# FP4 feed-forward stage: another scaling, deferred token statistics, and the residual addition placed ahead of the next quantisation

### Which function is being tuned?

```python
def fp4_quant_dequant(x):                 # blocks of 16 along the last dimension
    scale = max(|block|) / 6.0
    scale = jnp.maximum(scale, 1e-12)
    xn = xb / scale
    idx = jnp.searchsorted(_MID, jnp.abs(xn))
    q = _GRID[idx] * jnp.sign(xn) * scale
def fp4_linear(x, w):
    return fp4_quant_dequant(x) @ fp4_quant_dequant(w).T
...
gate = fp4_linear(x, w_gate); y = fp4_linear(x, w_up)
h = silu(gate) * y
return fp4_linear(h, w_down)
...
x = x + _L0_ffn_ref(_layernorm(x), w_gate, w_up, w_down)
x = x + _L1_xattn_ref(_layernorm(x), ctx_1024, ctx_1024)
```

### Which lines change?

The constant that makes ties round down goes into the divisor, so quant_head multiplies by the reciprocal with a plain tensor_tensor. The scale itself is computed on GpSimd from the block maxima. In VectorE's step the former finish is split: the residual addition of tile 2n-1 stands ahead of the quantisation of 2n+2, and the statistics of both tiles stand behind the product that follows. Aggregation and copy are left out; the raw statistics of each tile stay, and the next stage combines those of all 32 tiles at its start. (In fp4_stretch, for the weights, the constant changes its form only.)

```diff
-TIES_DOWN = 1.0 - 2.0 ** -22
+TIES_DOWN = 1.0 + 2.0 ** -22
...
-def quant_head(nc, dve, src, groups, amax, scale, inv, val, unit):
+def quant_head(nc, dve, src, groups, amax, div, inv, val, unit):
 
     n = src.shape[0]
     nc.vector.tensor_reduce(amax, src, X, ALU.max, apply_absolute_value=True)
     dve.drain()
-    nc.vector.tensor_scalar(scale, amax, 1.0 / 6.0, 1e-12, ALU.mult, ALU.max)
+    nc.vector.tensor_scalar(div, amax, TIES_DOWN / 6.0, 1e-12, ALU.mult, ALU.max)
     dve.drain()
-    nc.vector.reciprocal(inv, scale)
+    nc.vector.reciprocal(inv, div)
     dve.drain()
-    nc.vector.scalar_tensor_tensor(out=val, in0=src, scalar=TIES_DOWN, in1=inv.unsqueeze(2).to_broadcast([n, groups, BLK]),
-                                   op0=ALU.mult, op1=ALU.mult)
+    nc.vector.tensor_tensor(val, src, inv.unsqueeze(2).to_broadcast([n, groups, BLK]), ALU.mult)
     dve.drain()
...
                     nc.gpsimd.tensor_tensor(x_val[:], x_tmp[:], x_unit[:], ALU.subtract)
+                    nc.gpsimd.tensor_scalar(x_scale[:], x_amax[:], 1.0 / 6.0, 1e-12, ALU.mult, ALU.max)
                     pool.drain()
...
                     nc.gpsimd.tensor_tensor(h_tmp[:], h_val[:, q], h_unit[:, q], ALU.add)
+                    nc.gpsimd.tensor_scalar(h_scale[:, q], h_amax[:, q], 1.0 / 6.0, 1e-12, ALU.mult, ALU.max)
                     pool.drain()
...
-                    quant_head(nc, dve, hgroups(h[:]), GH, h_amax[:], h_scale[:, q], h_inv[:], h_val[:, q],
+                    quant_head(nc, dve, hgroups(h[:]), GH, h_amax[:, q], h_div[:], h_inv[:], h_val[:, q],
                                h_unit[:, q]).then_inc(stretched, 1)
 
-                def finish(m):
+                def residual(m):
                     dve.wait_ge(d_done, m + 1)
                     nc.vector.tensor_tensor(row(m), ps_d[:, 0:D], row(m), ALU.add).then_inc(x2_ready, 1)
+
+                def stats_of(m):
                     dve.drain()
-                    nc.vector.bn_stats(o_stats[:], row(m))
-                    dve.drain()
-                    nc.vector.bn_aggr(o_moments[:], o_stats[:])
-                    dve.drain()
-                    nc.vector.tensor_copy(k.mv[:, bass.ds(m, 1)].rearrange("p t s -> p (t s)"), o_moments[:])
+                    nc.vector.bn_stats(k.stats2[:, bass.ds(m, 1)].rearrange("p t s -> p (t s)"), row(m))
 
                 def step(n, i, p):
+                    if has(2 * n - 1, NT):
+                        residual(2 * n - 1)
                     if has(2 * n + 2, NT):
                         quant_h(2 * n + 2, 0)
-                    if has(2 * n - 1, NT):
-                        finish(2 * n - 1)
                     if has(2 * n + 3, NT):
                         hidden(2 * n + 3, 1)
+                    if has(2 * n - 1, NT):
+                        stats_of(2 * n - 1)
                     if has(n + 3, B):
                         add(n + 3, i + 1, p + 1)
                     if has(2 * n + 3, NT):
@@ -833,14 +833,17 @@
                     if has(n + 3, B):
                         shift_of(n + 3, 1 - p)
                     if has(2 * n, NT):
-                        finish(2 * n)
+                        residual(2 * n)
                     if has(2 * n + 4, NT):
                         hidden(2 * n + 4, 0)
+                    if has(2 * n, NT):
+                        stats_of(2 * n)
                     if has(n + 3, B):
                         quant_x(n + 3, 1 - p)
 
                 steps(dve, step)
-                finish(NT - 1)
+                residual(NT - 1)
+                stats_of(NT - 1)
...
-                nc.gpsimd.tensor_scalar(spread[:], k.mv[:, :, 1], EPS, None, ALU.add)
+                pool.wait_ge(spread_ready, 1)
+                nc.gpsimd.tensor_scalar(spread[:], spread[:], 1.0 / D, EPS, ALU.mult, ALU.add)
...
-                                                k.mv[:, bass.ds(n * TT + t, 1), 0],
+                                                k.mean2[:, bass.ds(n * TT + t, 1)],
...
+                even, odd = (lambda j: k.stats2[:, :, j]), (lambda j: k.stats2[:, :, 3 + j])
+                nc.vector.tensor_tensor(between[:], even(1), odd(1), ALU.subtract)
+                nc.vector.tensor_tensor(within[:], even(2), odd(2), ALU.add)
+                nc.vector.tensor_tensor(k.mean2[:], even(1), odd(1), ALU.add)
+                dve.drain()
+                nc.vector.tensor_tensor(between[:], between[:], between[:], ALU.mult)
+                nc.vector.tensor_scalar(k.mean2[:], k.mean2[:], 0.5, None, ALU.mult)
+                dve.drain()
+                nc.vector.scalar_tensor_tensor(out=spread[:], in0=between[:], scalar=D / 4.0, in1=within[:],
+                                               op0=ALU.mult, op1=ALU.add).then_inc(spread_ready, 1)
                 nc.vector.memset(kst[KS:KM], 1.0).then_inc(consts, 1)
                 dve.wait_ge(rstd_ready, 1)
                 dve_norm(dve, 0)
```

More of the change, by code:

```diff
@@ L73, in fp4_stretch @@
     dve.drain()
-    nc.vector.tensor_scalar(inv, inv, TIES_DOWN, None, ALU.mult)
+    nc.vector.tensor_scalar(inv, inv, 1.0 / TIES_DOWN, None, ALU.mult)
     dve.drain()
@@ L610, in stage_mix_ffn @@
         xn = sb("b_xn", [P, 2, TT, D])
-        x_amax, x_scale, x_inv = (sb("b_" + n, [P, GX]) for n in ("amax", "scale", "inv"))
+        x_amax, x_div, x_scale, x_inv = (sb("b_" + n, [P, GX]) for n in ("amax", "div", "scale", "inv"))
         x_val, x_unit, x_tmp = (sb("b_" + n, [P, GX, BLK]) for n in ("val", "unit", "tmp"))
@@ L616, in stage_mix_ffn @@
         h = sb("f_h", [P, FF])
-        h_amax, h_inv = (sb("f_" + n, [P, GH]) for n in ("amax", "inv"))
+        h_div, h_inv = (sb("f_" + n, [P, GH]) for n in ("div", "inv"))
+        h_amax = sb("f_amax", [P, 2, GH])
         h_scale = sb("f_scale", [P, 2, GH])
@@ L622, in stage_mix_ffn @@
         hqT = sb("f_hqT", [P, FCH, P])
-        o_stats = sb("f_stats", [P, 6])
-        o_moments = sb("f_moments", [P, 2])
         ps_h = psum("f_ps_h", [P, 4, 512])
@@ L795, in quant_x @@
                     after(dve, xq_ready, n)
-                    quant_head(nc, dve, groups(xn[:, p]), GX, x_amax[:], x_scale[:], x_inv[:], x_val[:], x_unit[:])
+                    quant_head(nc, dve, groups(xn[:, p]), GX, x_amax[:], x_div[:], x_inv[:], x_val[:], x_unit[:])
                     dve.drain()
@@ L964, in stage_window_attention @@
         spread = sb("c_spread", [P, NT])
+        between = sb("c_between", [P, NT])
+        within = sb("c_within", [P, NT])
         cv = sb("c_cv", [P, TT, D])
@@ L987, in stage_window_attention @@
         m_view = ps_m[:, 1].bitcast(BF16)[0:3 * HH, 0:S]
-        (ld_cv, rstd_ready, q_normed, q_turned, q_hi, q_rest, q_mid, q_split, q_stored, s_done, max_done,
+        (ld_cv, spread_ready, rstd_ready, q_normed, q_turned, q_hi, q_rest, q_mid, q_split, q_stored, s_done, max_done,
          st_done, exp_done, pv_done, ot_out, to_done, o_read, x3_ready, va_ready, m_split, tm_done, tm_out, mw, consts) = (
             sem("c_" + n) for n in (
-                "ld_cv", "rstd", "q_normed", "q_turned", "q_hi", "q_rest", "q_mid", "q_split", "q_stored", "s_done", "max_done",
+                "ld_cv", "spread", "rstd", "q_normed", "q_turned", "q_hi", "q_rest", "q_mid", "q_split", "q_stored", "s_done", "max_done",
                 "st_done", "exp_done", "pv_done", "ot_out", "to_done", "o_read", "x3",
@@ L1906, in xattn_ffn @@
         k.xr = sb("x", [P, NT, D])
-        k.mv = sb("moments_x", [P, NT, 2])
+        k.stats2 = sb("stats_x2", [P, NT, 6])
+        k.mean2 = sb("mean_x2", [P, NT])
         k.neghalf = sb("neghalf", [P, NT])
```

### Where does the old version spend its time?

One profiled execution on the slowest core, in us unless ns is written; L12 is line 12 of the kernel. 1 busy time (PEld: TensorE's weight loads), 2 busy tenths in 40 slices (PEclk: granted clock), 3 DMA queues, 4 the chain that ended last, 5 costly groups with the idle time before them and its releaser, 6 DMA issues. The chain is left out here.

```text
span 1439.9 us, 24262 instructions
## 1 busy us (share of the span) xinstructions
PE 1175.5 (82%) x6422; PEld 830.9 (58%) x6423; DVE 852.6 (59%) x2033; ACT 410.6 (29%) x755; POOL 523.0 (36%) x542
## 2 busy tenths in 40 slices
PE   4888407899999988199999999997478999999960
PEld 3777204566666666055565655557476777777740
DVE  3666563888888885377677777643582222222217
ACT  1444002222222221034444444442102333332310
POOL 0555431666566655221221212110003444444420
PEclk8999758999999999579999999996558999999985
DMA  5566312110111000335545455512101111211229
GB/s 163 170 223 204 117 22 67 44 44 25 41 44 44 22 0 1 95 69 143 138 120 134 104 134 134 135 42 81 37 0 50 63 62 62 62 62 60 64 60 331
DMA packets 92149, 124.97 MB, mean 87 GB/s; under 512 B 12353, under 2 KB 73666, under 8 KB 92114
## 3 DMA queue, kind: packets, MB, share of 16 engines
q1 hardware_dynamic: 68434, 78.78, 20.8%
q0 software_dynamic: 14080, 32.92, 7.0%
q10 hardware_dynamic: 9600, 12.85, 2.9%
HBM read 86.32 MB, written 37.78 MB: 86 GB/s over the span
## 5 line engine op out<-in xcount | busy, mean ns | idle before, releaser
L1181 DVE TENSOR_REDUCE c_negmax<-c_ps_s 128x2 f32<-128x512 f32 x256 | 164.7, 684 | 59.8 <-PE c_ps_s L1277 58.1
L1788 PE MATMUL e_ps_h<-w,e_xT 128*128 x576 | 185.0, 465 | 1.5 <-ACT e_xT L1708 1.5
L1149 ACT ACTIVATE c_probs<-c_ps_t 128x1024 f32<-128x1024 f32 x128 | 131.0, 1023 | 160.5 <-PE c_ps_t L1291 160.4
L896 PE MATMUL f_ps_h<-guT,b_qT 128*128 128x352 f32 x512 | 163.3, 474 | 3.8 <-ACT b_qT L743 3.7
L1788 PEld LDWEIGHTS e_ps_h<-w,e_xT 128*128 128x128 f32 x576 | 104.8, 192 | 49.0 <-issue 3.9
L896 PEld LDWEIGHTS f_ps_h<-guT,b_qT 128*128 128x128 f32 x512 | 97.5, 195 | 58.3 <-issue 9.7
L1682 POOL DMA_INDIRECT e_x<-x3n,e_idx x72 | 69.8, 969 | 168.9 <-DVE e_idx L1748 164.0
L1304 PE MATMUL c_ps_o<-c_probs,c_va 128*32 128x256 f32 x1024 | 127.6, 386 | 0.1
L907 PE MATMUL f_ps_d<-dnT,f_hqT 128*128 128x256 f32 (+1 forms) x384 | 97.3, 396 | 19.1 <-DVE x L814 17.2
L1748 DVE COPY e_idx<-token 128x1 int32 (+1 forms) x72 | 10.9, 153 | 171.5 <-PE e_ps_x L1777 171.2
L1289 PE MATMUL c_ps_t<-c_qst,c_kst 99*128 99x256 bf16 x512 | 93.5, 276 | 16.9 <-DMA c_qst<-c_mT 10.2
(11 more groups left out here) (282 smaller groups left out, 2141.1 us busy)
## 6 DMA issues: line engine op xcount, KB each, us to landing
o_y<-expert_out SPq DMA_DIRECT2D x32, 256.0 KB, 4.7
k_parts<-a_kp POOLq DMA_DIRECT2D x16, 384.0 KB, 3.0
c_kst<-k_parts SPq DMA_DIRECT2D x32, 192.0 KB
q_parts<-c_qp SPq DMA_DIRECT2D x16, 384.0 KB, 10.0
c_qst<-q_parts SPq DMA_DIRECT2D x32, 192.0 KB
w<-in_L_ffn_w_dram ACTq DMA_DIRECT2D x8, 704.0 KB, 7.3
a_x<-in_x_dram SPq DMA_DIRECT2D x16, 256.0 KB, 3.9
a_ctx<-in_ctx_dram SPq DMA_DIRECT2D x16, 256.0 KB, 4.6
```

Source lines behind the costliest of these rows:

```text
L896: a = nc.tensor.matmul(ps_h[:, q, 0:HALF], qT[:, p, t, c], k.guT[:, c, q * HALF:(q + 1) * HALF], start=(c == 0), stop=(c == CH - 1))
L1149: nc.scalar.activation(probs[:, g % 2], ps_t[:].rearrange("p h (t s) -> p h t s", t=TT), ACT.Exp).then_inc(exp_done, 1)
L1181: nc.vector.tensor_reduce(negmax[:, h], ps_s[:, j].rearrange("p (t s) -> p t s", t=TT), X, ALU.max, negate=True).then_inc(max_done, 1)
L1788: m = nc.tensor.matmul(ps_h[:, p, q, 0:EF], xT[:, p, c], w1[:, bass.ds(off + (c * 2 * EF + q * EF), EF)], start=(c == 0), stop=(c == CH - 1))
```

### How long did it take before?

| what | value |
|---|---|
| median of three executions | 1446.03 us (1444.26 to 1450.77) |
| the profiled execution, its own time | 1441.54 us |
| its span, first to last instruction | 1439.9 us |
| busy in the span: TensorE, VectorE, GpSimd | 1175.5, 852.6, 523.0 us |
| FP4 stage, 380 to 460 us: TensorE busy | 75.24 us |
| the same, VectorE busy | 70.68 us |
| the same, GpSimd busy | 48.91 us |
| the same, ScalarE busy | 19.29 us |

### Faster or slower?

Run time went up by 0.62%.

The changed kernel took 1456.05 us, the median of six executions (1449.25 to 1458.17), against 1445.14 us (1443.4 to 1450.77) for six of the kernel before. The ratio is 1.0062, with a 95% interval of 1.0033 to 1.0092: slower by 0.6%. The forecast was 1436 us.

The account below looks back on a forecast made before the run. VectorE was taken to bound the FP4 stage. A net 0.8 us saved a batch over some 14 full batches gave -11 us, the next stage's start about +1 us: forecast 1436 us, range 1428 to 1445.

Parts of the forecast that it names:

- VectorE bounds the stage, and works through it without waiting for anybody: FP4 stage, about 237 to 578 us: VectorE never waits in a 20.58 us batch, while TensorE stands 1.16 us each.
- 1.7 us a batch is removed: VectorE, statistics' end to product: aggregation, copy and their drains go, 0.85 us a tile, 1.7 us a batch.
- The new GpSimd instructions give back about 0.4 us: Three more small GpSimd instructions a batch lengthen its run, giving back about 0.4 us at two holds.
- 0.8 us saved a batch: FP4 stage: net saving of 0.8 us, between 0.4 and 1.16, over some 14 full batches: -11 us.
- The plain product is held alike: VectorE's product filling b_val: GpSimd's work holds it 0.91 us of 1.60, and the plain product alike, so little gain.
- The residual ahead of the quantisation takes TensorE's wait away: Moving the residual addition earlier removes TensorE's wait, 13.9 us over 12 batches, but no VectorE work.
- TensorE's floor is 19.4 us a batch: FP4 stage: TensorE's limit is the 20.58 us batch less its 1.16 us wait, 19.4 us.
- The next stage begins 1 us later: Start of the next stage: six small VectorE instructions before its reciprocal root, about 6 x 0.20 = +1 us.
- The way that was named as the strongest to the other side: Holds swallow all savings; the next stage's 1 us and 32 longer GpSimd runs at 0.2 us remain: 1453 us.

### Why was the prediction wrong?

The main cause of the slowdown: the three small GpSimd instructions that the change adds to each batch lengthen GpSimd's runs over its tiles, and VectorE's scaling is held until passes of those runs are through. Added alone to the kernel before, they made it slower by 0.93% (1457.26 us against 1442.4); taken alone out of the changed kernel, they left 1439.46 us, 0.2% faster than before with an interval that just reaches no difference. With the small instructions kept but GpSimd's subtraction over each hidden tile (1.68 us) left out, and VectorE's program as in the changed kernel, it took 1429.22 us.

- **VectorE bounds the stage, and works through it without waiting for anybody: this is the step that failed.** It waits on no semaphore, but part of its busy time is a wait for GpSimd. The prediction took 0.91 us of one product (b_val) for such a hold, and counted the rest as work. Take a group's mean less what the instruction takes unheld (b_val 0.69, the product of a hidden tile, f_val, 0.89, the scale or divisor of x 0.18 and of a hidden tile 0.19, the copy of a tile's mean and variance 0.17 us) and count two hidden tiles a batch. Before, the holds are 0.91 (b_val) + 0.44 (f_val) + 0.19 (scale of x) + 0.11 (hidden scales) + 0.75 (copies) = 2.40 us of a batch of 20.50. In the changed kernel, without copies, they are 0.85 + 0.79 + 1.13 + 0.60 = 3.37 us. The Trainium skill, "SBUF — State Buffer", section "SBUF: two separate sides", states that VectorE's second port pair is shared with GpSimd as an exclusive lock, held for the whole instruction. The trace agrees: GpSimd's pass ended at 433.78 us, and a VectorE instruction of 0.18 us that had started at 432.22 ended at 433.82.
- **1.7 us a batch is removed: of this 0.75 us was a hold.** The two copies of 128 x 2 took 0.545 us each and 0.17 us where GpSimd was idle; from 300 to 540 us each ended 0.02 to 0.03 us after the first of GpSimd's three passes over a hidden tile. With them gone, VectorE comes earlier to the next instruction that can be held, and this one waits for a later pass: the divisor of x ends 0.03 to 0.04 us after the second, and in every second batch a hidden divisor 0.03 to 0.06 us after the third. So the holds came back without any longer run of GpSimd: with the three GpSimd instructions taken out of the changed kernel they were 2.51 us, no less than the 2.40 before (its run over a hidden tile is 5.06 us in both kernels), and the batch was 20.06 us, only 0.44 below the 20.50.
- **The new GpSimd instructions give back about 0.4 us: mis-sized, by taking VectorE's 0.20 us for 44 columns.** On GpSimd it took 0.36 us, with 0.14 us to the next pass. GpSimd's run over a hidden tile grew from 5.06 to 5.50 us on average, and the batch fell by 0.85 us when they were taken out. So the net was not 0.8 us saved a batch but -0.44 + 0.85 = 0.41 us lost. VectorE's own account says the same: the aggregation and the copies were 0.70 us of its work, the holds grew by 0.97 us, and 0.16 us of waiting for TensorE's hidden product came in, +0.43 us; drains and overlaps are left out of this sum.
- **The plain product is held alike: right.** b_val took 1.54 us in the changed kernel and 0.69 where GpSimd was out of the way. What the plain product or the deferred statistics are worth alone was not run.
- **The residual ahead of the quantisation takes TensorE's wait away: right, and not enough.** TensorE's 13.9 us for the residual in 240 us became 1.7, but it then stood 13.6 us for the addition of the next batch, which VectorE's holds delay (6.1 us without the new GpSimd instructions). With the residual put back behind the quantisation the batch was 21.25 us instead of 20.91, so this part of the change does help.
- **TensorE's floor is 19.4 us a batch: right to 0.13 us.** With GpSimd's run shortened the batch fell to 19.27 us, TensorE busy 237.83 of 240.
- **The next stage begins 1 us later: nearly right;** 0.6 us in the traces.
- The way that was named as the strongest to the other side, holds that swallow all that is saved, came nearest; its time was 1453 us, and any slowdown of over 0.5% had a chance of 0.07, far too low. That its 0.4 us for two longer runs is the growth of the batch is luck: it is 0.85 us of longer holds less 0.44 us that was saved.

### What carries over to other kernels?

An engine that waits on no semaphore can still be bounded by another: compare an instruction's mean with its shortest time for the same shape, and look whether its end falls on the end of an instruction of the engine that shares its ports. Time saved ahead of such a hold can be lost in it: here the copies went with their 0.75 us of holds a batch, and with GpSimd's work as before the holds were no shorter (2.51 us, before 2.40). Work moved to a half idle GpSimd lengthens the run that holds. A small instruction that is oddly slow (0.55 us for two columns) may be a hold, and the hold can move to the next candidate when the instruction is removed.

### What did the runs show of the hardware?

The hold works both ways. In one batch of the changed kernel VectorE's product had the ports, and GpSimd's instruction on two columns waited: VectorE's timeline,

```profile
405.88 1.30 DVE L589 TENSOR_TENSOR f_val<-f_h,f_inv 128x704 f32<-128x704 f32 x1
```

and GpSimd's:

```profile
406.40 0.86 POOL L680 TENSOR_SCALAR b_spread<-b_moments 128x2 f32<-128x2 f32 x1
```

VectorE's product ends at 407.18 and GpSimd's instruction at 407.26; elsewhere (426.94 us) the same one took 0.23. In the next batch VectorE's divisor waited there for GpSimd instead (1.34 us at 425.67), and these two patterns alternate, as do the batches of 20.66 and 21.16 us. Whether the order of the holds also differs between executions, and so makes their spread, was not tried.
